# A GNN layer on one core: counting of first rows merged with the graph layer's products, rows' part with two buffers of each kind, x added in the mix layer

## The chip, the cores and the metric

The kernel runs on one core of one Trainium2 chip (trn2). The metric is the device time of one execution in microseconds (us). TensorE is called PE below, its weight loads PEld, VectorE DVE, ScalarE ACT, GpSimd POOL, and SyncE, which here only issues DMAs, SP.

## The reference, cut to what matters

One layer on 6250 nodes of 256 features has three parts. The result of the first two is added to `x`; the third works on that sum.

```python
xn = layernorm(x)
x = x + gnn(xn, src, dst, edge_attr) + mix(xn)
x = x + ffn(layernorm(x), g_edges)      # graph attention as a gate, four experts

def gnn(x, src, dst, edge_attr):
    msg = relu(x[src] + edge_attr @ W_edge + b_edge)      # 100000 edges
    h = (1 + eps) * x + segment_sum(msg, dst)
    h = relu(h @ W1 + b1) @ W2 + b2
    h = (h - mean(h, 0)) * rsqrt(var(h, 0) + 1e-5) * gamma + beta   # over all nodes
    return relu(h)
```

`mix` is linear attention with two layer norms. The graph attention of `ffn` needs its 131072 edges sorted by destination, and for each of the 6250 nodes the position at which its edges begin: its **first row**.

## The kernel before, in words

Nodes are padded to 49 tiles of 128 (`NT`) and handled in 7 steps of 7 tiles (`STEPS`, `ST`; 896 nodes, `SN`). The program is a row of stages; each ends with a barrier of all engines. Every engine has its own list of instructions, in the order in which the code is written, and waits on semaphores.

- `stage_norm` makes `xn`, and its transposed copy `xT_d`, in device memory.
- `stage_edges` runs over 98 groups of 1024 edges. POOL issues 8 indirect DMAs per group, which gather rows of `xn` into three buffers `xg`. PE projects the edge attributes (`pre`), DVE adds the gathered rows (`messages`), ACT rectifies, PE sums by destination with one-hot matrices (`hot`), DVE adds that to `agg`. Two other works are fitted in between: the sort of the attention's edges on DVE (`sort_edges`), and the mix layer (class `Mix`), 4 tiles in every 7 groups. Its methods `sync`, `tensor`, `scalar`, `vector_early` and `vector_late` are called once a group; phase `r` of the seven picks the step. In phase 1, `norm` (L1003 to L1009) finishes the tiles of the step before, in phase 2 SP stores them to `mix_d`.
- `stage_places` counts first rows: for each of the 49 node tiles PE multiplies a matrix `holds` with the high and low parts of the sorted destinations (L795, L796) into one of two PSUM buffers `run`; DVE counts one half of it (L750), ACT the other (L779).
- `stage_gnn` has two blocks. The first takes 7 steps through the two products of the graph layer, in loops on the engines: SP loads a step of `xT_d`, DVE adds it to `agg` (`h0T`, L1410), PE multiplies by `w1` and `w2` (`feature_block`, L1344; 4 pieces of 448 nodes each), ACT takes the pieces out of two PSUM buffers `fm`. Then DVE makes the statistics over all nodes (L1419). The second block, the rows' part, turns each step back to rows (`tb`, L1566), adds `x` (L1605) and `mix_d` (L1608), stores the sum, normalises (L163 to L180), turns the result over (`tp`, L197), stores it, projects it (`gp`, L1579) and makes the attention's logits (L1619 to L1629), which POOL scatters into `starts_d` with 49 indirect DMAs (L1518). There is one buffer for each of `x_in`, `mix`, `x2`, `x3`, `xT` and `hT`.
- `stage_attend` and `stage_output` follow.

Of the kernel before, what the change touches and what calls it, by code (L numbers as in the profile page):

```python
# [232 lines left out]
def sort_edges(pg, dve, ch, loaded, made):  # L233
# [94 lines left out]
    pg.sorted_key = now.bitcast(I32)  # L328
# [323 lines left out]
def stage_places(pg):  # L652

    nc, a = pg.nc, pg.a
    with ExitStack() as st:
        sb = lambda n, s, d=F32: st.enter_context(nc.sbuf_tensor("s_" + n, s, d))  # L660
        pb = lambda n, s, d=F32: st.enter_context(nc.psum_tensor("s_" + n, s, d))
        half = RUN // 2
        nodes = sb("nodes", [P, NPAD])
        back, ahead, wrap = sb("back", [P, P]), sb("ahead", [P, P]), sb("wrap", [P, P])
        beyond, base_f = sb("beyond", [P, 1]), sb("base_f", [P, 1])
        base = sb("base", [P, 1], BF16)
        node_i = sb("node_i", [P, NT], I32)
        node_f, node_h, spare_row = sb("node_f", [P, NT]), sb("node_h", [P, NT]), sb("spare_row", [P, NT])
        dst_i, high_i, low_i = (sb(n, [P, RUN], I32) for n in ("dst_i", "high_i", "low_i"))
        high, low = sb("high", [P, RUN], BF16), sb("low", [P, RUN], BF16)  # L670
        ends, stop, start = sb("ends", [P, 1]), sb("stop", [P, 1]), sb("start", [P, 1])
        holds = sb("holds", [P, NPAD], BF16)
        under = [sb(f"under{i}", [P, half], BF16) for i in range(2)]
        under_a = [sb(f"under_a{i}", [P, half], BF16) for i in range(2)]
        less, signs = sb("less", [P, NT]), sb("signs", [P, NT])
        row_f = sb("row_f", [P, NT])
        run = [pb(f"run{i}", [P, 2, half]) for i in range(2)]
        bases = pb("bases", [P, NT])
        small = pb("small", [P, NT])
        made, places_made, steps = pg.sem("s_made"), pg.sem("s_places_made"), pg.sem("s_steps")  # L680
        ends_ready, start_ready, holds_ready = pg.sem("s_ends_ready"), pg.sem("s_start_ready"), pg.sem("s_holds_ready")
        run_ready, low_free, high_free = pg.sem("s_run_ready"), pg.sem("s_low_free"), pg.sem("s_high_free")
        half_ready, bases_ready = pg.sem("s_half_ready"), pg.sem("s_bases_ready")
        first_ready, next_ready, zeroed = pg.sem("s_first_ready"), pg.sem("s_next_ready"), pg.sem("s_zeroed")
        with nc.Block() as block:
            @block.sync
            def _(sp):
                z = pg.zeros[:, 0:START * GC].unsqueeze(1).to_broadcast([P, NG, START * GC])
                rows = pg.starts_d[0:P * RUN, :].rearrange("(p c) k -> p (c k)", p=P).rearrange("p (r z) -> p r z", z=START * GC)
                sp.dma_start(rows, z).then_inc(zeroed, 16)  # L690
                sp.wait_ge(zeroed, 16)

            @block.gpsimd
            def _(pool):
                nc.gpsimd.iota(nodes[:, :], pattern=[[1, NPAD]], base=0, channel_multiplier=0,
                               allow_small_or_imprecise_dtypes=True).then_inc(made, 1)
                nc.gpsimd.iota(node_i[:, :], pattern=[[P, NT]], base=0, channel_multiplier=1).then_inc(made, 1)
                nc.gpsimd.iota(base_f[:, :], pattern=[[0, 1]], base=0, channel_multiplier=RUN,
                               allow_small_or_imprecise_dtypes=True).then_inc(made, 1)
                nc.gpsimd.iota(pg.low_place[:, :], pattern=[[P, LB]], base=0, channel_multiplier=1,  # L700
                               allow_small_or_imprecise_dtypes=True).then_inc(places_made, 1)
                nc.gpsimd.iota(pg.high_place[:, :], pattern=[[1, HIGH]], base=0, channel_multiplier=0,
                               allow_small_or_imprecise_dtypes=True).then_inc(places_made, 1)
                for t in (back, ahead, wrap):
                    nc.gpsimd.memset(t[:, :], 0.0).then_inc(made, 1)
                nc.gpsimd.memset(beyond[:, :], 0.0).then_inc(made, 1)
                pool.wait_ge(made, 7)

                nc.gpsimd.affine_select(out=back[:, :], in_=back[:, :], compare_op=ALU.not_equal, fill=1.0,
                                        base=1, pattern=[[-1, P]], channel_multiplier=1).then_inc(made, 1)  # L710

                nc.gpsimd.affine_select(out=ahead[:, :], in_=ahead[:, :], compare_op=ALU.not_equal, fill=1.0,
                                        base=-1, pattern=[[-1, P]], channel_multiplier=1).then_inc(made, 1)
# [69 lines left out]
            def _(pe):  # L783
# [4 lines left out]
                for t in range(NT):  # L788
                    if t >= 2:
                        pe.wait_ge(low_free, t - 1)  # L790
                        pe.wait_ge(high_free, t - 1)
# [1607 lines left out]
```

## Time and profile before

| | us |
|---|---|
| median of the 3 runs shown (2947.60 to 2960.54) | 2948.55 |
| the profiled execution | 2956.12 |
| its span, first to last instruction | 2954.4 |
| edge stage, within the span | 220 to 1303 |
| counting of first rows | 1303 to 1382 |
| products and statistics of the graph layer | 1382 to 1504.5 |
| rows' part | 1504.5 to 1664.4 |
| attention and output | 1664.4 to the end |

The page gives busy time by engine over the whole span: PE 78%, DVE 63%, POOL 61%, ACT 30%. Such shares are means over stages with different limits, so they are read stage by stage. In a timeline row the columns are the start, the busy time of the row, engine, line, operation and tiles; a bracket at the end tells how long the engine had stood idle before and who ended that. "PEclk" is the granted clock of PE as a share of 2.4 GHz, so that 0.50 is the lower of its two levels, 1.2 GHz.

### The profile page before, as it was taken

What the parts mean: (1) busy time and instruction counts of PE and PEld (TensorE: products, weight loads), DVE (VectorE), ACT (ScalarE), POOL (GpSimd) and SP (SyncE); (2) the same over time, 40 slices, a digit from 0 to 9 for tenths busy, and PEclk for the clock granted to TensorE, in tenths of its full rate; (3) what the DMA queues carried; (4) which work ended last, traced back from release to release, by engine and by line L of the source; (5) the groups of instructions that cost most, each with busy time, mean ns of one, the idle gap of its engine ahead of it and who ended that gap; (6) DMA issues with size and microseconds to landing.
All of it is one profiled execution on the core that took longest, in us unless ns stands there. A gap on an engine that the chain in (4) does not pass through costs nothing. (4 is left out here: it accounts for less than half of the span.)

```text
span 2954.4 us, 36637 instructions
## 1 busy us (share of the span) xinstructions
PE 2297.1 (78%) x12940; PEld 1844.3 (62%) x12945; DVE 1847.1 (63%) x3944; ACT 875.4 (30%) x1370; POOL 1787.6 (61%) x1732
## 2 busy tenths in 40 slices
PE   5878999999999999957935289999999999975300
PEld 4657788788887778843425266677667766765300
DVE  4527888888888888545156555555555555556477
ACT  2433444444444444415312022222222222210000
POOL 2147777777777777740003577777777777774510
PEclk9989999999999999978965589999999999997555
DMA  8345555555555545520136522323222332221618
GB/s 179 140 149 163 170 160 166 169 167 160 164 163 152 161 148 157 169 80 26 62 113 203 167 60 55 73 67 73 68 60 67 73 67 60 61 65 39 242 49 289
DMA packets 263950, 358.83 MB, mean 121 GB/s; under 512 B 70005, under 2 KB 205922, under 8 KB 263478
## 3 DMA queue, kind: packets, MB, share of 16 engines
q1 hardware_dynamic: 153478, 216.21, 22.2%
q0 software_dynamic: 66624, 111.87, 15.8%
q10 hardware_dynamic: 43632, 27.92, 3.5%
q8 instruction: 130, 2.13, 0.3%
q14 instruction: 86, 0.70, 0.1%
HBM read 269.25 MB, written 86.59 MB: 120 GB/s over the span
## 5 line engine op out<-in xcount | busy, mean ns | idle before, releaser
L1133 POOL DMA_INDIRECT e_xg<-xb_d,src_i x784 | 843.8, 1076 | 267.3 <-issue 242.8
L1890 POOL DMA_INDIRECT a_got<-table_d,order x808 | 788.5, 976 | 264.8 <-issue 245.6
L1263 PE MATMUL e_pre<-e_w_edge,e_eaT 128*128 128x256 f32 x1568 | 399.1, 400 | 62.6 <-DVE e_msg L1193 59.5
L1953 PE MATMUL a_yp<-a_w,a_hT 128*128 128x256 f32 x1568 | 363.4, 391 | 71.4 <-DVE a_y L2036 71.4
L1267 PE MATMUL e_part<-e_hot,e_msg 128*128 128x128 f32 x3136 | 391.5, 276 | 25.9 <-ACT e_msg L1159 24.6
L1267 PEld LDWEIGHTS e_part<-e_hot,e_msg 128*128 128x128 f32 x3136 | 373.9, 192 | 36.9 <-ACT e_msg L1159 31.6
L1953 PEld LDWEIGHTS a_yp<-a_w,a_hT 128*128 128x128 f32 x1568 | 304.6, 196 | 134.1 <-DVE a_y L2036 82.6
L1263 PEld LDWEIGHTS e_pre<-e_w_edge,e_eaT 128*128 128x128 f32 x1568 | 302.2, 202 | 114.9 <-issue 75.4
L1942 PE MATMUL a_hp<-a_xT,a_w 128*128 128x448 f32 x896 | 342.1, 540 | 0.0
L1920 ACT ACTIVATE a_hT<-a_hp,a_b 128x448 f32<-128x448 f32 x224 | 133.7, 635 | 642.0 <-PE a_hp L1942 641.7
L1193 DVE TENSOR_TENSOR e_msg<-e_pre,e_xg 128x1024 f32<-128x1024 f32 x196 | 231.7, 1217 | 100.5 <-PE e_pre L1263 57.4
L1790 PE MATMUL a_bank<-a_table,a_hot 128*128 128x192 bf16 (+1 forms) x2592 | 229.9, 251 | 50.9 <-DVE a_hot L1776 50.9
L1942 PEld LDWEIGHTS a_hp<-a_xT,a_w 128*128 128x128 f32 x896 | 168.1, 190 | 156.1 <-issue 151.2
L1790 PEld LDWEIGHTS a_bank<-a_table,a_hot 128*128 128x128 bf16 x2592 | 224.1, 99 | 57.4 <-DVE a_hot L1776 52.2
L1159 ACT ACTIVATE e_msg<-e_msg 128x1024 f32<-128x1024 f32 x196 | 205.9, 1051 | 107.1 <-DVE e_msg L1193 98.5
L1518 POOL DMA_INDIRECT starts_d<-starts,start_row x49 | 47.0, 960 | 296.4 <-DVEq L1631 283.6
L2036 DVE TENSOR_TENSOR a_y<-a_yp,a_b 128x256 f32<-128x256 f32 x196 | 80.1, 420 | 207.9 <-PE a_yp L1953 207.9
L1154 ACT ACTIVATE e_eaT<-e_tp 128x512 f32<-128x512 f32 x196 | 116.9, 596 | 213.4 <-PE e_tp L1254 195.4
L1801 DVE SCALAR_TENSOR_TENSOR a_masked<-high_place,a_high,a_bank 128x208 f32<-128x208 f32 x216 | 92.9, 430 | 134.7 <-PE a_bank L1790 132.9
L1182 DVE TENSOR_TENSOR e_hot<-place,dst_f 128x1024 f32<-128x1024 f32 x98 | 120.2, 1227 | 30.0 <-DVE agg L1198 28.9
L1254 PE MATMUL e_tp<-ident,e_ea 128*128 128x128 f32 x784 | 125.1, 285 | 14.8 <-DMA e_w_edge<-w_edge 6.7
L1254 PEld LDWEIGHTS e_tp<-ident,e_ea 128*128 128x128 f32 x784 | 100.8, 148 | 36.9 <-issue 14.0
(381 smaller groups left out, 2964.0 us busy)
## 6 DMA issues: line engine op xcount, KB each, us to landing
e_ea<-edge_attr SPq DMA_DIRECT2D x97, 512.0 KB
y_d<-a_y SPq DMA_DIRECT2D x28, 896.0 KB, 4.5
c_y<-y_d SPq DMA_DIRECT2D x28, 896.0 KB, 10.7
a_got<-table_d,order POOLq DMA_INDIRECT x808
e_xg<-xb_d,src_i POOLq DMA_INDIRECT x784
sums_d<-a_scaled SPq DMA_DIRECT2D x32, 384.0 KB
a_lows<-low_d SPq DMA_DIRECT2D x28, 384.0 KB
xn_d<-n_xn SPq DMA_DIRECT2D x7, 896.0 KB, 7.9
```

The costliest lines, as they stand in the source:

```text
L1133: pool.indirect_dma_start(out=xg[g % XG][:, t, :], out_offset=None, in_=pg.xb_d, in_offset=bass.IndirectOffsetOnAxis(ap=pg.src_i[:, g, t:t ...
L1159: nc.scalar.activation(half, half, ACT.Relu).then_inc(relu_done, 1)
L1182: return nc.vector.tensor_tensor(out=out[:, :, :], in0=pg.place[:, :].unsqueeze(1).to_broadcast([P, EB, WIN]), in1=rows.unsqueeze(2).to_br ...
L1193: nc.vector.tensor_tensor(out=msg[g % 2][:, h * EQ:(h + 1) * EQ, :], in0=pre[h][:, :, :], in1=xg[g % XG][:, h * EQ:(h + 1) * EQ, :], op=AL ...
L1254: last = nc.tensor.transpose(tp[:, t, :], ea[g % 2][:, h * EQ + t, :], pg.ident[:, :])
L1263: last = nc.tensor.matmul(pre[q // 2][:, q % 2 * 2 + t, :], eaT[g % 2][:, 2 * q + t, :], w_edge[:, :], start=True, stop=True)
L1267: return nc.tensor.matmul(out[:, h, :], msg[b][:, t, h * P:(h + 1) * P], one_hots[:, t, :], start=(t == 0), stop=(t == EB - 1))
L1790: last = self.nc.tensor.matmul(self.banks[g % 2][:, 0:n], self.hot[:, q, t * P:(t + 1) * P], rows, start=(q == 0 and s == 0), stop=(q == L ...
L1890: pool.indirect_dma_start(out=got[k % 2][:, t, :], out_offset=None, in_=pg.table_d, in_offset=bass.IndirectOffsetOnAxis(ap=pg.order[:, k * ...
L1920: nc.scalar.activation(hT[e % 2][:, f, h * HN:(h + 1) * HN], hp[n % 4][:, :], ACT.Gelu, bias=b1[:, e, f:f + 1]).then_inc(hidden_out, 1)
L1942: last = nc.tensor.matmul(hp[n % 4][:, :], w1[:, e, c, f * P:(f + 1) * P], xT[i % 2][:, c, h * HN:(h + 1) * HN], start=(c == 0), stop=(c = ...
L1953: last = nc.tensor.matmul(yp[(k * ST + j) % 2][:, :], hT[e % 2][:, f, j * P:(j + 1) * P], w2[:, e, f, :], start=(f == 0), stop=(f == FC - 1))
```

## The change

`stage_places` and the first block of `stage_gnn` become one block, `block_places`. Its order on PE is a list of 14 quads, four pieces of one product each (`QUADS`: step 0 of `w1`, then by turns the next step of `w1` and a step of `w2`). From quad 4 on a node tile is counted behind each piece, two behind the fourth. The products use three buffers `fm` instead of two, two `xT`, two `hT`, and `agg` itself takes the sum that was `h0T`. The statistics of a step follow its products. The loops on the engines are unrolled.

```diff
+def quads():
+    order = [(0, 0)]
+    for i in range(STEPS):
+        if i + 1 < STEPS:
+            order.append((0, i + 1))
+        order.append((1, i))
+    return order
+def quad_tiles(q, n):
+    t = (q - TILES_FROM) * QUAD_TILES + n       # TILES_FROM = 4, QUAD_TILES = 5
+    count = 2 if n == 3 else 1
+    return range(t, min(t + count, NT)) if q >= TILES_FROM else range(0)
...
+        @block.sync                              # block_places
+            load(0)
+            load(1)
+            sp.dma_start(rows, z).then_inc(zeroed, 16)
+            for i in range(2, STEPS):
+                sp.wait_ge(h0_ready, i - 1)
+                load(i)
...
+        @block.vector
+            own(0)
+            own(1)
+            run_places()
+            own(2)
+            run_holds()
+            for q, (kind, i) in enumerate(QUADS):
+                if q >= TILES_FROM - 1:
+                    if kind == 0 and i + 1 < STEPS:
+                        own(i + 1)
+                    if kind == 1:
+                        stats_of(i - 1)
+                for n in range(4):
+                    for t in quad_tiles(q, n):
+                        lower(t)
+            stats_of(LAST)
...
+        @block.tensor
+                if q == TILES_FROM:
+                    pe.wait_ge(holds_ready, 1)
...
+                    for t in quad_tiles(q, n):
+                        count(t)
```

The rows' part becomes `block_rows`, with two buffers each of `x_in`, `x2`, `x3` (in the space of `agg`), `xT` and `hT`, four `tb`, two `tp`, two `gp`. The load of `x` and the addition of `mix` are gone: `mix_d` now holds `x` too. SP issues all stores and loads; DVE makes the logits of a step two steps later, between the statistics and the normalising.

```diff
+            load(0)                              # block_rows, SP
+            load(1)
+            for i in range(STEPS):
+                sp.wait_ge(x2_ready, i * NU + NU)
+                sp.dma_start(node_rows(pg.x2_d, i), rows_of(x2[i % 2])).then_inc(x2_stored[i % 2], 16)
+                if i + 2 < STEPS:
+                    load(i + 2)
+                if i >= 1:
+                    store_x3T(i - 1)
+                if i >= 2:
+                    store_table(i - 2)
...
+            for i in range(STEPS):               # DVE
+                add_rows(i)
+                if i >= 2:
+                    logits(i - 2)
+                normal_rows(i)
+            logits(LAST - 1)
+            logits(LAST)
...
+            turn_back(0)                         # PE
+            for i in range(STEPS):
+                if i + 1 < STEPS:
+                    turn_back(i + 1)
+                turn(i)
+                if i > 0:
+                    project(i - 1)
+            project(LAST)
```

In the mix layer, inside the edge stage, SP loads four tiles of `x` for each mix step into the space of `order`, and DVE adds them before the store.

```diff
         if r == 2 and 0 < k <= MIX_STEPS:
             self.store(sp, k - 1)
+        if r == 2 and 0 < k < MIX_STEPS:
+            self.load_x(sp, k)
...
         if r == 1 and 0 < k <= MIX_STEPS:
-            self.norm(dve, ch, 2 * k, self.y[(k - 1) % 2], mix_tiles(k - 1), self.g2, self.be2)
+            n, y = mix_tiles(k - 1), self.y[(k - 1) % 2]
+            self.norm(dve, ch, 2 * k, y, n, self.g2, self.be2)
+            dve.wait_ge(self.x_loaded, k * 16)
+            ch(V.tensor_tensor(out=y[:, 0:n, :], in0=y[:, 0:n, :], in1=self.x[:, 0:n, :], op=ALU.add))
             dve.sem_inc(self.out_ready, 1)
```

PE, counting of first rows, before (the last of the 49 tiles, `run` is the PSUM buffer and `bases` a column of offsets) and the first product behind it:

```order
L795 MATMUL s_run<-s_high,s_holds 128x512
L796 MATMUL s_run<-s_low,s_holds 128x512
L795 MATMUL s_run<-s_high,s_holds 128x512
L796 MATMUL s_run<-s_low,s_holds 128x512
L798 MATMUL s_bases<-s_base,s_holds 128x1
L802 MATMUL s_small<-first_f,s_ahead 128x49
L803 MATMUL s_small<-first_f,s_wrap 128x49
...
L1344 MATMUL g_fm<-g_h0T,g_w 128x448 x2
```

PE at the same work in the changed kernel, from the first quad to the second counted tile (`s_counts` holds `bases` and `small`):

```order
L1517 MATMUL s_fm<-agg,g_w 128x448 x16
L1502 MATMUL s_counts<-s_ends,s_back 128x1
L1520 MATMUL s_fm<-g_hT,g_w 128x448 x8
L1517 MATMUL s_fm<-agg,g_w 128x448 x8
L1520 MATMUL s_fm<-g_hT,g_w 128x448 x2
L1491 MATMUL s_run<-s_high,s_holds 128x512
L1492 MATMUL s_run<-s_low,s_holds 128x512
L1491 MATMUL s_run<-s_high,s_holds 128x512
L1492 MATMUL s_run<-s_low,s_holds 128x512
L1494 MATMUL s_counts<-s_base,s_holds 128x1
L1520 MATMUL s_fm<-g_hT,g_w 128x448 x2
```

The counted tiles moved from ahead of all products to between the pieces of quads 4 to 13.

DVE, one step of the rows' part, before (`g_x` stands for `x2` and `x3`):

```order
L1605 TENSOR_TENSOR g_x<-g_x_in,g_tb 128x512 x3
L1605 TENSOR_TENSOR g_x<-g_x_in,g_tb 128x256
L1608 TENSOR_TENSOR g_x<-g_x,g_mix 128x1792
L163 BN_STATS g_stats<-g_x 128x6 x7
L167 BN_AGGR g_mv<-g_stats 128x2 x7
L169 TENSOR_SCALAR g_rstd<-g_mv 128x7
L171 RECIPROCAL g_rstd<-g_std 128x7
L180 TENSOR_SCALAR g_x<-g_x,g_mv,g_rstd 128x256 x7
L1619 COPY rows<-g_gp 128x7x16
```

And in the changed kernel (`agg` is the space of `x_in`, `x2` and `x3`):

```order
L1677 TENSOR_TENSOR agg<-agg,j_tb 128x512 x3
L1677 TENSOR_TENSOR agg<-agg,j_tb 128x256
L1682 BN_STATS j_stats<-agg 128x6 x7
L1685 BN_AGGR j_mv<-j_stats 128x2 x7
L1687 TENSOR_SCALAR j_rstd<-j_mv 128x7
L1701 COPY rows<-j_gp 128x7x16
L1704 TENSOR_TENSOR j_prod<-rows,g_att_s 128x112
L1706 TENSOR_REDUCE rows<-j_prod 128x7x4
L1709 TENSOR_TENSOR j_prod<-rows,g_att_d 128x112
L1711 TENSOR_REDUCE starts<-j_prod 128x7x4
L1692 RECIPROCAL j_rstd<-j_std 128x7
L180 TENSOR_SCALAR agg<-agg,j_mv,j_rstd 128x256 x7
```

The full-width addition of `mix` is gone, and the five logit instructions of an earlier step moved ahead of the normalising.

## Rows read from the trace of the kernel before

**Rows 1.** Busy time by stretch: stretch, length, engines' busy (instructions), PEclk, DMA share, GB/s.
```profile
220.00:1303.00 1083.00, 986.88 (x6186) 869.58 (x6186) 844.64 (x1312) 464.81 (x643) 827.14 (x767) 0.96 0.51 158
1303.00:1382.00 79.00, 48.95 (x246) 21.91 (x251) 60.48 (x127) 38.16 (x98) 10.32 (x13) 0.85 0.11 34
1382.00:1489.00 107.00, 88.96 (x224) 43.01 (x224) 16.63 (x12) 35.52 (x56) 0.00 (x0) 0.94 0.19 60
1504.50:1664.40 159.90, 78.32 (x392) 68.37 (x392) 81.33 (x233) 31.06 (x49) 47.03 (x49) 0.55 0.53 165
```
**Rows 2.** POOL's gathers: group in the edge stage (busy, mean ns, idle), and min/median/max ns.
```profile
L1133 POOL DMA_INDIRECT e_xg<-xb_d,src_i x767 | 827.1, 1078 | 235.9 <-issue 211.4 <-DVE e_msg L1193 24.4
L1133 POOL DMA_INDIRECT e_xg<-xb_d,src_i x784: 942/949/1990, 198.2 to 1281.9; - x196
```
**Rows 3.** Groups by form, DVE in the edge stage.
```profile
L1182 DVE TENSOR_TENSOR e_hot<-place,dst_f 128x1024 f32<-128x1024 f32 x97 | 119.0, 1227 | 28.9 <-DVE agg L1198 28.9
```
**Rows 4.** Timeline, start of the counting stage.
```profile
1304.28 0.64 SPq L690 DMA_DIRECT2D starts_d<-zeros  x1
...
1310.14 0.85 DVE L726 TENSOR_SCALAR order<-key_a 128x1024 int32<-128x1024 int32 x1
...
1316.30 3.49 DVE L744 TENSOR_SCALAR s_holds<-s_nodes,s_start 128x6272 bf16<-128x6272 f32 x1
1319.82 6.75 DVE L745 SCALAR_TENSOR_TENSOR s_holds<-s_nodes,s_stop,s_holds 128x6272 bf16<-128x6272 f32 x1
```
**Rows 5.** Counting: PE's first product of two tiles in a row; min/median/max ns of DVE's count.
```profile
1334.49 0.38 PE L795 MATMUL s_run<-s_high,s_holds 128*128 128x512 bf16 x1
...
1335.38 0.38 PE L795 MATMUL s_run<-s_high,s_holds 128*128 128x512 bf16 x1
...
L750 DVE TENSOR_SCALAR_CACHE_REDUCE s_under<-s_run,s_node_f x49: 749/750/752, 1328.6 to 1377.2; 128x512 bf16<-128x512 f32 x49
```
**Rows 6.** Timeline, first steps of the graph layer's products.
```profile
1388.11 2.08 DVE L1410 SCALAR_TENSOR_TENSOR g_h0T<-g_xT,g_gain,agg 128x1792 f32<-128x1792 f32 x1 [5.08 <-DMA g_xT<-xT_d]
1390.34 8.95 PE L1344 MATMUL g_fm<-g_h0T,g_w 128*128 128x448 f32 x16 [10.81 <-DVE g_h0T L1410]
...
1400.29 6.28 PE L1344 MATMUL g_fm<-g_hT,g_w 128*128 128x448 f32 x16 [1.00 <-ACTq L1442]
...
1406.40 6.18 PE L1344 MATMUL g_fm<-g_h0T,g_w 128*128 128x448 f32 x16
```
**Rows 7.** Timeline of DVE: statistics, first addition of the rows' part.
```profile
1487.12 14.79 DVE L1419 BATCH_NORM_STATS2 g_bstats<-g_h2T 128x6 f32<-128x448 f32 x28 [18.36 <-ACTq L1449]
...
1512.46 0.69 DVE L1605 TENSOR_TENSOR g_x<-g_x_in,g_tb 128x512 f32<-128x512 f32 x1 [7.22 <-DMA g_mix<-mix_d]
```
**Rows 8.** Timeline, one step of the rows' part, statistics to the next additions.
```profile
1591.61 2.38 DVE L163 BATCH_NORM_STATS2 g_stats<-g_x 128x6 f32<-128x256 f32 x7
...
1591.78 4.41 PE L1579 MATMUL g_gp<-g_wg,g_xT 128*128 128x16 f32 x28 [0.52 <-ACTq L209]
...
1595.61 2.35 DVE L180 TENSOR_SCALAR g_x<-g_x,g_mv,g_rstd 128x256 f32<-128x256 f32 x7
1598.11 0.27 DVE L1619 COPY rows<-g_gp 128x112 f32<-128x112 f32 x1 [0.15 <-DVE g_x L180]
...
1599.56 0.27 DVE L1629 TENSOR_REDUCE starts<-g_prod 128x28 f32<-128x112 f32 x1
1599.68 2.16 ACT L1529 ACTIVATE g_hT<-g_h2T,g_shift,g_scale 128x896 f32 x2 [4.34 <-DMA x3T_d<-g_xT]
...
1605.57 0.69 DVE L1605 TENSOR_TENSOR g_x<-g_x_in,g_tb 128x512 f32<-128x512 f32 x1 [5.74 <-DMA g_mix<-mix_d]
...
1607.71 3.26 PE L197 MATMUL g_tp<-ident,g_x 128*128 128x128 f32 x14
```
**Rows 9.** Timeline, end of the rows' part: last normalising, last scatter.
```profile
1634.97 2.35 DVE L180 TENSOR_SCALAR g_x<-g_x,g_mv,g_rstd 128x256 f32<-128x256 f32 x7
...
1657.26 0.96 POOL L1518 DMA_INDIRECT starts_d<-starts,start_row  x1 [0.30 <-issue]
```

More of the change, by code:

```diff
@@ L327, in sort_edges @@
     ch.wait()
-    pg.sorted_key = now.bitcast(I32)
+    pg.sorted_key, pg.free_keys = now.bitcast(I32), (other.bitcast(I32), spare.bitcast(I32))
 def advance(steps, n):
@@ L832, in __init__ @@
         self.x1 = sb("m_x1", [P, MT, C])
+        self.x = pg.order[:, :].bitcast(F32).rearrange("p (j c) -> p j c", c=C)
         self.sums = [sb(f"m_sums{b}", [P, MT, KC, P + HH]) for b in range(2)]
@@ L876, in load_x1, with load_x @@
         sp.dma_start(self.x1[:, 0:mix_tiles(k), :], self.rows(self.pg.xn_d, k)).then_inc(self.x1_loaded, 16)
+    def load_x(self, sp, k):
+        if k > 0:
+            sp.wait_ge(self.out_ready, k)
+        first, n = k * MT, mix_tiles(k)
+        if first + n < NT:
+            sp.dma_start(self.x[:, :, :], self.rows(self.pg.a["x"], k)).then_inc(self.x_loaded, 16)
+        else:
+            assert n == 1
+            sp.dma_start(self.x[0:N_NODES - first * P, 0, :], self.pg.a["x"][first * P:N_NODES, :]).then_inc(self.x_loaded, 16)
     def store(self, sp, k):
@@ L1370, in load_gnn_weights @@
     return 160
+HALF = NPAD // 2
+TILES_FROM = 4
+QUAD_TILES = 5
+def quads():
[5 more added lines that the diff above has]
+    return order
+QUADS = quads()
+assert (len(QUADS) - TILES_FROM) * QUAD_TILES >= NT
+def quad_tiles(q, n):
+    t = (q - TILES_FROM) * QUAD_TILES + n
+    count = 2 if n == 3 else 1
+    return range(t, min(t + count, NT)) if q >= TILES_FROM else range(0)
+LOW = 9
+LB = 1 << (LOW - 7)
@@ L1373, in stage_gnn @@
 def stage_gnn(pg):
-    nc, a = pg.nc, pg.a
+    nc = pg.nc
     pg.table_d = pg.dram("table_d", [NPAD, ROW]).ap()
@@ L1379, in stage_gnn @@
         sb = lambda n, s, d=F32: st.enter_context(nc.sbuf_tensor("g_" + n, s, d))
[L1380 removed]
         h2T = sb("h2T", [P, KC, NPAD])
[L1382 removed]
+        xT = [sb(f"xT{b}", [P, KC, SN]) for b in range(2)]
+        hT = [sb(f"hT{b}", [P, KC, SN]) for b in range(2)]
         scale, shift = sb("scale", [P, KC]), sb("shift", [P, KC])
[L1384 removed]
@@ L1643 @@
+        with ExitStack() as part:
+            block_places(pg, part, h2T, xT, hT, scale, shift)
+        with ExitStack() as part:
+            block_rows(pg, part, h2T, xT, hT, scale, shift)
 PICK = 512 // (STATE + 1)
```

730 lines of the change are left out of this document (357 added, 373 removed).

## The prediction

> **What bounds the kernel now.** I read first the busy time by stretch, because a share over the whole span mixes stages with different limits. In the edge stage PE is busy 987 of 1083 us, POOL 827 [rows 1]; but the group of POOL's gathers shows 211 us of idle time that only issuing ends, and 24 us that DVE ends [rows 2]. So POOL has 827 + 211 + 24 = 1062 of 1083 us taken up, and paces that stage; PE follows close behind. In the stretches behind it no engine is full: in the counting PE is busy 49 of 79 us, in the products 89 of 107, and in the rows' part no engine above 81 of 160 [rows 1]. There the question is who waits for whom, which the timelines tell. In the counting PE stands until DVE has made `holds`, whose second half alone takes 6.75 us [rows 4]. In the products the first one waits 5.08 us for a load, and the last statistics (14.79 us) begin only when all products are out [rows 6, 7]. In the rows' part DVE's additions wait 5.74 us for a DMA, issued after the store of the only `x2`, and ACT's rectifying waits 4.34 us for the store of the only `xT` [rows 8]. A step takes about 19 us there, from such waits and not from work. The change touches these stretches, 1303 to 1664.4, in all 361 us, and slightly the edge stage.
>
> **Merged block.** It starts where the counting starts, at 1304.3 [rows 4]. The sum goes along PE.
> - First load and `own(0)`: 5.08 + 2.08 us and a hand-off [rows 6], 7.3 us.
> - 14 quads of 16 matmuls. The first runs at the lower clock, 8.95 us, the others start 1400.29 to 1406.40, so 6.1 us apart [rows 6]: 8.95 + 13 x 6.1 = 88.3 us.
> - 49 counted tiles. Two first products in a row start 1334.49 and 1335.38 [rows 5], so a tile is 0.89 us of PE where it waits for no buffer: 43.6 us. The small product at quad 2 adds 0.5 us, an estimate of mine from the idle and start-up around such rows.
> - Does PE wait? Behind `own(0)` and `own(1)` DVE makes the number parts, seven instructions over 1024 columns at 0.85 us or less [rows 4], about 6.6 us with small ones; the third load lies behind the 2.5 MB of zeros in SP's list; then come `own(2)`, 2.08 us, and `holds`, 3.49 + 6.75 us [rows 4]. I get `holds` ready about 33 us into the block; PE reaches quad 4 at 7.3 + 8.95 + 3 x 6.1 + 0.5 = 35 us. So nothing, with 2 us of cover; if the third load is later by 10 us, 8 us are lost. In quads 4 to 13, DVE has per quad five tiles at 0.75 us [rows 5] and 2.1 us of `own` or statistics, 5.9 us, and ACT four pieces at 35.52/56 = 0.63 and five tiles at 38.16/49 = 0.78 [rows 1], 6.4 us, against 6.1 + 5 x 0.89 = 10.5 us of PE. PE is the bound.
> - Behind the last tile: counting it 1 us, statistics of one step 2.1 (4 of the 28 in 14.79 us [rows 7]), aggregate 1, then rows, scale and first rows as now, and the end of the block: 8.3 us in all.
>
> Sum: 7.3 + 88.3 + 0.5 + 43.6 + 8.3 = 148 us, so the rows' part starts at 1452.3 instead of 1504.5: **52 us less**. Of this 14.8 us are statistics that now lie under products, 22 us the wait of the first count for `holds` (1304.3 to 1326.6), the rest the gaps of PE between tiles and quads.
>
> **Rows' part.** Loads and stores have two buffers, so they leave the chain: per step 0.9 MB of `mix_d` in, `x2` and `xT` out, 2.8 MB, about 11 us even at 250 GB/s, with two steps of lead. That rate is from the step shown: from the start of its statistics at 1591.61, when its sum is complete and stored, four transfers of 0.9 MB (two stores, two loads) are through when the wait ends at 1605.57 [rows 8], 3.6 MB in 14 us. What is left of a step has two loops.
> - DVE alone: four additions 2.7 (0.69 each, the last half as long, with gaps); statistics to normalising 1591.61 to 1595.61, 4.0, of which 0.5 waits for the root, now under the logits; logits 1598.11 to 1599.83, 1.75 with a gap; normalising 1595.61 to 1598.11, 2.5 [rows 8]. In all 10.5 us.
> - Through PE: from the normalised rows on turning 3.26, projection 4.41 [rows 8], hand-offs 0.5, logits 1.75, normalising 2.5: 12.4 us. This is at the lower clock, which the stretch has most of the time (PEclk 0.55 [rows 1]). The projection of a step whose PE had the higher clock takes near 3.3 us, and then DVE's loop is the longer one.
>
> PE would be busy 11 of 12.4 us, more than the half it is now, so I expect the higher clock part of the time and take 11.3 us a step. The first normalising ends 14.5 us after the start: before, the first addition waited 7.22 us for two loads [rows 7]; now it needs one, as the product's first did with 5.08 us [rows 6], so 5.4 with its issue, then 2.7 + 4.0 + 2.4 us of the DVE work above. The second step adds 8.9 (no logits yet), five more add 11.3 each: 79.9 us to the last normalising. The tail grows, since the logits of the last two steps come behind it: projection of step 5 and its logits 9.7 us, then 14 scatters of 1.26 us back to back (17.7 us), 0.96 and 0.30 idle each [rows 9], then 6.2 us to the next stage, as now from 1658.2 [rows 9] to 1664.4 [rows 1]: 33.6 us, where before it was 1664.4 - (1634.97 + 2.35) = 27.1. Together 113.5 us against 159.9: **46 us less**.
>
> **Mix layer.** The addition of `x` is 13 DVE instructions of 128 x 1024, two operands in SBUF, of 1.23 us as the one-hot of the same shape [rows 3], and 13 loads of 0.5 MB. DVE has room (845 of 1083 us), but the stage is POOL's. POOL's gather takes 949 ns at the median and 1078 ns in the mean [rows 2]: 767 x 0.129 = 99 us are lost to something that lengthens single gathers. Spread over all 845 us of DVE that is 0.12 us per us of DVE, so 13 x 1.23 x 0.12 = 2 us; laid wholly on the 97 one-hots it is 1.02 us for each such instruction, 13 us. I take 6 us, between the two. A lower bound of 0 stands too, since PE's and DVE's own waits can cover it. The trace shows POOL slowed in part of the cases only; the Trainium skill (SBUF — State Buffer, Who interferes with whom) says that a DVE instruction with two SBUF inputs and a GpSimd instruction that reads SBUF block each other fully. By that rule each addition would cost POOL its whole 1.23 us, 16 us in all, and 10 us would come off the gain; that is the second rival.
>
> **Sum.** -52 - 46 + 6 = -92 us. The profiled execution, 2956.1 us, would become 2864. It lies 7.6 us above the median of the runs shown; that median, 2948.55, becomes **2857**.
>
> **Rivals.**
> 1. *The rows' part is paced by transfers or hand-offs.* Against: two buffers of each kind, two steps of lead. For: all transfers now stand in one SP list, where the store of `xT` and the table wait in front of the next `x2`; DMA share is 0.53 already [rows 1]. At 15 us a step, five steps cost 18 us more: about 2875.
> 2. *POOL is held for the whole of each addition.* 16 us instead of 6, and a few more if DVE comes so late in phase 1 that POOL waits for it: 2867 to 2872.
> 3. *The change doesn't make a pipeline of the rows' part.* If the waits on alternating buffers still close a loop through the store, a step stays near 19 us, and only the merged block and the addition count: -52 + 6, minus little: about 2900.
> 4. *Slower: PE stays at the lower clock in the merged block.* The work there is 84 us of products and 44 us of counting at the higher clock. The rows show the first quad at 8.95 us instead of 6.1 [rows 6]; both old stretches had PEclk 0.85 and 0.94 [rows 1], with gaps. If waits of PE for `fm` and `run` in the new order kept it at 1.2 GHz, 128 us would be added, and the kernel would stand at 2985. It turns from gain to loss when over 92 us of that work run at the lower level. Against it: PE should wait for little there.
>
> **How the numbers follow.** A measurement of this kernel tells a change of about 0.5% (15 us) from none. Chances: the forecast 0.64, rival 1 0.14, rival 2 0.10, rival 3 0.06, rival 4 0.04, and 0.02 for losses elsewhere that cancel the gain. The forecast and the first three are faster by over 0.5%: 0.94, of which I give 0.01 back to each of the other outcomes for costs that no row shows: 0.92 faster, 0.03 same, 0.05 slower. Range: below, additions at 0 to 2 us, DVE's 10.5 us a step and a slightly shorter start make 2838; above, 13 to 16 us for the additions, 14 us a step and a late third load make 2857 + 10 + 13 + 8 = 2888. This takes in rivals 1 and 2 and leaves out 3, 4 and the rest.
>
> **What would show it.** In the changed profile: the first instruction of the attention near 1572 (1664 - 92, all within the span); in the merged block PE busy over 85% with PEclk near 0.95; `holds` done before quad 3 ends; the rows' part near 114 us with steps of 10.5 to 12.5 us and no DVE wait for `mix_d` after the first; 14 scatters back to back at the end. The edge stage should be 0 to 16 us longer, with POOL still without waits for DVE. Wrong would be: steps of the rows' part that end in waits for stores, PE at half clock in the merged block, or an edge stage longer by more than 16 us.

## The result and the profile after

The changed kernel took 2868.1 us in the median (2865.35 to 2876.39), beside 2951.77 for the kernel before on the same chip: 0.9716 of it, 95% interval 0.9696 to 0.9736. Run a second time beside other kernels it stood at 0.969 (0.9676 to 0.9703), 2865.7 us. The forecast was 2857 us within 2838 to 2888, a gain of 92 us; the runs show 84 and 93. So direction, place and size are right. The profiled execution took 2868.46 us with a span of 2866.7.

Busy time by stretch of the changed kernel, in the columns of [rows 1]: edge stage, merged block, rows' part, and attention with output.

```profile
220.00:1301.00 1081.00, 985.67 (x6184) 868.05 (x6182) 857.88 (x1322) 464.06 (x642) 827.60 (x765) 0.96 0.53 163
1302.00:1451.00 149.00, 134.36 (x475) 64.66 (x475) 85.56 (x173) 73.81 (x155) 4.56 (x13) 0.95 0.19 61
1451.50:1570.40 118.90, 74.62 (x392) 68.52 (x392) 65.12 (x226) 29.88 (x49) 47.17 (x49) 0.59 0.55 168
1570.40:2866.00 1295.60, 949.05 (x5166) 720.27 (x5166) 737.84 (x1984) 226.90 (x323) 843.20 (x858) 0.87 0.34 91
```

The two stretches of counting and products were 79 and 107 us with PE busy for 49 and 89 [rows 1]; with the parts between them they took 200 us, from the first transfer behind the edge stage at 1304.28 to the first load of the rows' part. Now it is one block of 149 us in which PE is busy for 134, nine tenths. The rows' part shrank from 159.9 to 119 us. The edge stage has 13 us more of DVE work (857.88 against 844.64), and its stretch is 1081 us against 1083.

The timeline of the merged block: its start (DVE's `own`, PE's first two quads, `holds`, PE's quad 4) and, near its end, PE's piece and tile and DVE's last statistics.

```profile
1307.52 2.08 DVE L1357 SCALAR_TENSOR_TENSOR agg<-g_xT,g_gain,agg 128x1792 f32<-128x1792 f32 x1 [5.08 <-DMA g_xT<-xT_d]
1309.66 14.00 PE L1517 MATMUL s_fm<-agg,g_w 128*128 128x448 f32 x32 [9.53 <-DVE agg L1357]
...
1320.29 2.08 DVE L1357 SCALAR_TENSOR_TENSOR agg<-g_xT,g_gain,agg 128x1792 f32<-128x1792 f32 x1 [2.35 <-DMA g_xT<-xT_d]
...
1327.85 6.88 DVE L1396 SCALAR_TENSOR_TENSOR s_holds<-s_nodes,s_stop,s_holds 128x3136 bf16<-128x3136 f32 x2
...
1335.75 1.67 PE L1520 MATMUL s_fm<-g_hT,g_w 128*128 128x448 f32 x4
...
1437.84 1.75 PE L1520 MATMUL s_fm<-g_hT,g_w 128*128 128x448 f32 x4
...
1440.32 1.75 PE L1520 MATMUL s_fm<-g_hT,g_w 128*128 128x448 f32 x4
...
1443.64 2.15 DVE L1364 BATCH_NORM_STATS2 s_bstats<-g_h2T 128x6 f32<-128x448 f32 x4
```

`holds` is ready at 1334.73, and PE comes to quad 4 at 1335.75: the cover that the forecast put at 2 us is 1 us. From then on a piece of a quad and a tile take 2.48 us together (1437.84 to 1440.32), and only 4 of the 28 statistics are left behind the last tile, 2.15 us instead of 14.79 [rows 7].

In the rows' part the timeline of DVE and PE shows the first addition, two normalisings with the logits between them, and the projections of a shorter and a longer step.

```profile
1458.28 1.88 DVE L1677 TENSOR_TENSOR agg<-agg,j_tb 128x512 f32<-128x512 f32 x3 [6.22 <-DMA agg<-mix_d]
...
1490.06 3.47 PE L1651 MATMUL j_gp<-g_wg,g_xT 128*128 128x16 f32 x28
...
1493.57 0.27 DVE L1701 COPY rows<-j_gp 128x112 f32<-128x112 f32 x1 [1.14 <-PE j_gp L1651]
...
1495.67 2.35 DVE L180 TENSOR_SCALAR agg<-agg,j_mv,j_rstd 128x256 f32<-128x256 f32 x7
...
1501.36 5.99 PE L1651 MATMUL j_gp<-g_wg,g_xT 128*128 128x16 f32 x28
...
1507.39 0.28 DVE L1701 COPY rows<-j_gp 128x112 f32<-128x112 f32 x1 [3.66 <-PE j_gp L1651]
...
1509.50 2.35 DVE L180 TENSOR_SCALAR agg<-agg,j_mv,j_rstd 128x256 f32<-128x256 f32 x7
```

No addition behind the first waits for a DMA, where the old one stood 5.74 us [rows 8]. What DVE waits for now is PE's projection. The same steps by stretch, from normalising to normalising:

```profile
1484.40:1495.70 11.30, 9.73 (x61) 8.85 (x59) 9.26 (x33) 4.20 (x7) 6.78 (x8) 0.65 0.83 249
1495.70:1509.50 13.80, 11.65 (x55) 10.99 (x54) 9.24 (x32) 4.20 (x7) 6.73 (x8) 0.50 0.87 280
1509.50:1519.60 10.10, 8.22 (x61) 7.28 (x59) 9.20 (x33) 4.21 (x7) 6.79 (x8) 0.84 0.59 186
1519.60:1533.40 13.80, 9.38 (x43) 8.74 (x42) 9.24 (x33) 2.27 (x5) 6.72 (x8) 0.50 0.53 162
```

The length of a step follows PEclk: 13.8 us where the whole step has the lower level (0.50, 1.2 GHz), 10.1 where most of it has the higher. DVE's work is 9.2 us in each.

### The profile page after: what moved, and what is told of

Same layout as the page of the kernel before. It is cut to its first block and busy times, and to the rows that moved or that the text cites. A ratio compares the mean times of both kernels' runs of the same rounds, so it can differ in the third digit from the quotient of the medians.

```text
span 2866.7 us, 36159 instructions
## 1 busy us (share of the span) xinstructions
PE 2290.4 (80%) x12945; PEld 1844.0 (64%) x12945; DVE 1839.4 (64%) x3954; ACT 874.2 (30%) x1370; POOL 1784.9 (62%) x1732
## 6 DMA issues: line engine op xcount, KB each, us to landing
c_y<-y_d SPq DMA_DIRECT2D x28, 896.0 KB, 10.1
```

## The experiments

Each kernel is the changed one with one edit, if nothing else is said, and times are set against the kernel before on the same chip. For lengths of the rows' part and the merged block I take the time between the first transfers of two stages. By that measure the rows' part of the changed kernel took 119.4 us in the first profile and 116.5 in the second, the merged block 148.9 and 149.3. Four experiments below hold the same code for the rows' part (the rows' part alone, the two on the addition of x, and the last one), and in these six profiles it took 116.5 to 119.4 us; the merged block, wherever its code is the same, took 148.9 to 150.3. Differences smaller than these spreads show nothing.

**One part at a time.**

```diff
-        block_places(...)
+        stage_places(pg); pg.end_stage(); products as before
```

> The counting stage and the products as two stages again, as in the kernel before; the rows' part with two buffers and the x added in the mix layer stay. Theory (the three parts add up): the rows' part is worth what its two stretches show, 159.9 to 118.9 us, so -41, and the addition of x costs between -2 and +3 us in the edge stage: about 2911 us (2905 to 2917), with the rows' part again 117 to 121 us long. Rival (the rows' part profits from the merged block in front of it, which leaves other loads and another clock): less than 30 us gained, over 2920.

```diff
-        block_rows(...)
+        rows' part as before, loading x; no load_x, no addition of x in the mix layer
```

> Only the merged block; the rows' part is that of the kernel before, with one buffer of each kind, and nothing adds x in the edge stage. Theory: 201.6 us of counting and products become 149, so -52 us: about 2900 us (2895 to 2905), the rows' part again near 160 us. Rival (the parts don't add up, and part of the merged block's gain belongs to the new rows' part that can start earlier on its loads): less than 45 us gained.

The first stood at 0.9864 (0.9849 to 0.988) of 2955.58 us, 40 us less, with a rows' part of 117.8 us; the second at 0.9827 (0.9811 to 0.9842), 51 us less, with a merged block of 149.4. Theory holds: the parts add up to 91 us, and each has its gain without the other.

**The changed kernel again**, for its spread and that of the attention.

> The changed kernel once more, as the reference for the three kernels beside it: 0.97 to 0.974 of the kernel before. The stretch from the first transfer of the attention to the end was 1290.0 us before and 1295.9 after, and 1291.3, 1291.4, 1294.0 and 1294.2 us in four kernels whose attention is the same code. Theory (spread from run to run): here it lies anywhere from 1290 to 1297. Rival (the change itself makes the attention 6 us longer): again 1295 to 1297.

From the first transfer of the attention to the end it took 1291.8 us here. Over all profiles of this study this stretch, always the same code, lies between 1290.0 and 1295.9. The first profile of the changed kernel is the upper end of that spread and the one of before the lower: the 6 us between them are no effect of the change.

**What the addition of x costs.**

```diff
-                mix.load_x(sp, 0)
...
-            ch(V.tensor_tensor(out=y[:, 0:n, :], in0=y[:, 0:n, :], in1=self.x[:, 0:n, :], op=ALU.add))
```

> As changed, but the mix layer's output is left without x: 13 loads of 0.5 MB and 13 additions of 128 x 1024 are taken out of the edge stage, so x is missing in what the kernel gives. Theory: the gathers' mean stood at 1076 ns before and 1080 ns after, so the addition costs at most 3 us: 2865 to 2869 us, the last addition into agg within 3 us of 1300.6. Forecast's value: 6 us less, 2862. Rival (POOL is held for the whole of each addition): 16 us less, about 2852.

0.9695 (0.9678 to 0.9711), the same as with x (0.969 and 0.9716). In the four profiles of this study without the addition (this one, the kernel before, the merge alone, and the one further below with x in the rows' part) the stage behind the edges began at 1300.04 to 1306.38, on average 1303.9; in nine with one addition at 1302.39 to 1307.29, on average 1305.2. So one addition costs about 1 us, less than the spread. To see its price it was multiplied:

```diff
-            ch(V.tensor_tensor(out=y[:, 0:n, :], in0=y[:, 0:n, :], in1=self.x[:, 0:n, :], op=ALU.add))
+            for op in (ALU.add, ALU.subtract, ALU.add, ALU.subtract, ALU.add):
+                ch(V.tensor_tensor(out=y[:, 0:n, :], in0=y[:, 0:n, :], in1=self.x[:, 0:n, :], op=op))
```

> As changed, but the mix layer adds x, takes it off, adds it, takes it off and adds it again: five DVE instructions of two operands in SBUF for each of the 13 additions, 52 more of 1.2 us, 64 us of DVE work in the edge stage. It multiplies by four what one addition costs. Theory (POOL isn't held, since the gathers' mean rose from 1076 to 1080 ns only): the edge stage 0 to 12 us longer. Forecast's 6 us for 13: 24 us longer. Rival (POOL is held for the whole of each): 64 us longer, the gathers' mean near 1160 ns.

0.9926 (0.9904 to 0.9948), 2929.46 us, and the merged block began at 1365.41: some 60 us later. Theory had 0 to 12 us and missed; the rival's size came true, but not by its mechanism. The group of POOL's gathers in the edge stage, first of the changed kernel, then with five operations (columns as in [rows 2]):

```profile
L997 POOL DMA_INDIRECT e_xg<-xb_d,src_i x765 | 828.2, 1083 | 234.5 <-issue 210.8 <-DVE e_msg L1057 23.8
```

```profile
L998 POOL DMA_INDIRECT e_xg<-xb_d,src_i x769 | 831.7, 1082 | 292.5 <-issue 215.4 <-DVE e_msg L1058 77.0
```

A gather takes 1083 and 1082 ns in the mean, so what grew is not the gathers: POOL's wait for DVE's `e_msg`, which frees the buffer of the gathered rows, went from 23.8 to 77.0 us. The 53 us more over 12 full steps of the mix layer are 4.4 us a step, for four operations of 1.22 us: nearly all of their time lands on POOL.

Does DVE hold a gather at all? Three gathers and the DVE instructions beside them in the changed kernel: a `messages` addition (one operand in PSUM), a sum of the mix layer, and the addition of x (both with two operands in SBUF).

```profile
373.44 1.22 DVE L1057 TENSOR_TENSOR e_msg<-e_pre,e_xg 128x1024 f32<-128x1024 f32 x1 [2.60 <-PE e_pre L1127]
373.61 0.94 POOL L997 DMA_INDIRECT e_xg<-xb_d,src_i  x1 [0.30 <-issue]
...
375.80 1.23 DVE L881 TENSOR_TENSOR e_m_sums<-e_m_sums,e_m_x 128x1024 f32<-128x1024 f32 x1 [1.13 <-ACT e_m_sums L842]
376.11 1.74 POOL L997 DMA_INDIRECT e_xg<-xb_d,src_i  x1 [0.30 <-issue]
...
389.74 1.22 DVE L888 TENSOR_TENSOR e_m_sums<-e_m_sums,order 128x1024 f32<-128x1024 f32 x1
390.04 1.75 POOL L997 DMA_INDIRECT e_xg<-xb_d,src_i  x1 [0.30 <-issue]
```

It does. The first gather takes its 0.94 us; the others last until 0.82 us behind the end of the DVE instruction that they began in. In the whole edge stage of the kernel before, of 127 gathers that began within a `messages` addition none took over 1.0 us; of 88 that began within a one-hot (two operands in SBUF) 81 did, 1.35 us in the mean, and 85 ended 0.81 to 0.83 us behind it. Each of the 12 full additions of x holds one gather, in all nine profiles that have it, for 6.8 to 8.8 us together. And the 784 gathers together take 842.5 to 844.5 us in the four profiles without the addition and 846.6 to 849.2 in the nine with it. With five additions in a row only the first holds a gather:

```profile
400.07 6.26 DVE L889 TENSOR_TENSOR e_m_sums<-e_m_sums,order 128x1024 f32<-128x1024 f32 x5
400.37 1.75 POOL L998 DMA_INDIRECT e_xg<-xb_d,src_i  x1 [0.30 <-issue]
...
402.42 0.95 POOL L998 DMA_INDIRECT e_xg<-xb_d,src_i  x1 [0.30 <-issue]
```

The additions follow one another every 1.25 us and so do the gathers, so the two fall into step: each gather behind the first begins just before an addition ends, and needs no more than its 0.95 us. That is why the mean gather didn't grow with five.

On DVE's side a single addition finds room. The waits of DVE for PE's sums (us in total, times, longest; from 300 to 1200 us) without the addition, and in the changed kernel:

```profile
DVE agg L1057 <- PE e_part L1126: 22.3, 12, 3.5
```

```profile
DVE agg L1062 <- PE e_part L1131: 10.0, 12, 2.2
```

Twelve waits are each about 1.0 us shorter, of the 1.22 us that an addition takes (22.3 to 22.7 us in the four profiles without it, 9.6 to 10.0 in the nine with one). Five additions are longer than the longest of these waits, 3.5 us, and then POOL waits for its buffer.

**Why a step of the rows' part took 19 us.** Three edits each put back one thing that the old part had.

```diff
             rectify(0)
-            rectify(1)
             for i in range(STEPS):
                 act.wait_ge(var_ready, i + 1)
                 nc.scalar.activation(std[:, :], rstd[:, :], ACT.Sqrt).then_inc(std_ready, 1)
+                if i >= 1:
+                    act.wait_ge(x3T_stored[(i - 1) % 2], ((i - 1) // 2) * 16 + 16)
+                if i + 1 < STEPS:
+                    rectify(i + 1)
...
-                if i + 2 < STEPS:
-                    rectify(i + 2)
```

> As changed, all buffers double, but ACT's list in the rows' part is that of the kernel before: behind the root of a step it waits until the store of the transposed rows of the step before has landed, and only then rectifies the next step. Theory (the 19 us of the old step came mostly from this wait: copies, store, rectify, turn back, turn, copies are a loop): the store took 7 to 9.6 us from its issue to the end of ACT's wait in the kernel before; with 2.2 for rectifying, 3.3 for turning back, 3.3 for turning and 0.5 for the copies a step is 15 to 18 us instead of 12, five or six steps, 15 to 35 us more, and the rows' part is 130 to 150 us long. Rival (the old step came from the transfers of rows, and ACT's list doesn't matter once these have two buffers): within 4 us of the changed kernel.

0.9794 (0.9778 to 0.9811), and the rows' part took 142.9 us, 24 to 26 more. The timeline of one step:

```profile
1483.68 1.44 DVE L1678 TENSOR_TENSOR agg<-agg,j_tb 128x512 f32<-128x512 f32 x2 [7.90 <-PE j_tb L1630]
...
1488.95 0.36 SPq L1562 DMA_DIRECT2D x3T_d<-g_xT  x1
...
1497.29 2.16 ACT L1602 ACTIVATE g_hT<-g_h2T,g_shift,g_scale 128x896 f32<-128x896 f32 x2 [7.51 <-DMA x3T_d<-g_xT]
```

Issued at 1488.95, the store is through when ACT rectifies at 1497.29, and then PE turns back what DVE has been waiting for. Theory holds: steps of 13 to 21 us, three of five about 17, with two buffers of everything.

```diff
-                sp.dma_start(rows_of(x_in[i % 2]), node_rows(pg.mix_d, i)).then_inc(in_ready[i % 2], 16)
+                sp.dma_start(rows_of(x_in[0]), node_rows(pg.mix_d, i)).then_inc(in_ready[i % 2], 16)
...
-                if i + 2 < STEPS:
-                    load(i + 2)
+                if i + 1 < STEPS:
+                    load(i + 1)
```

(and `x2[0]` for `x2[b]`)

> As changed, but the rows' part has one buffer for the mixed rows that come in and one for the summed rows, as the kernel before; the transposed rows, the normalised rows and the banks keep two. A load is then issued behind the store of the step before, and the additions wait for both. Theory (the second buffers of the loads are what took DMA out of the step): DVE has 7.9 us between the additions of two steps; two transfers of 0.9 MB issued together, with the store of the transposed rows behind them, take 7 to 11 us by the forecast's 250 GB/s; so the additions end in a wait for DMA again, steps of 12 to 15 us, 0 to 15 us more in all. Rival (with one load instead of two, one buffer is enough and the old 19 us came from the order of the engines' queues): steps as in the changed kernel, 11 to 12 us, the same time within 3 us.

0.9716 (0.9693 to 0.9738), and the rows' part 123.7 us, 4 to 7 more. DVE waits for the load again in three steps, by 1.84, 2.62 and 1.51 us:

```profile
1481.76 2.22 DVE L1676 TENSOR_TENSOR agg<-agg,j_tb 128x512 f32<-128x512 f32 x4 [2.62 <-DMA agg<-mix_d]
```

The others wait for the projection as before. Theory has the wait, the rival is nearer in size.

```diff
+                load_rows(sp, x_own[i % 2], a["x"], i, in_ready[i % 2])
...
+                ch(V.tensor_tensor(out=rows_of(x_in[b]), in0=rows_of(x_in[b]), in1=x_own[b][:, :, :], op=ALU.add))
```

> As changed, but x is added in the rows' part again (one more load of 0.9 MB and one more addition of 128 x 1792 a step, with two buffers of their own) and not in the mix layer. Theory (in the slow steps the addition lies beside the projection, in the fast ones it is on DVE's loop): 2 us for each of two or three fast steps, 1 to 2 us for the first load, in all 4 to 8 us more in the rows' part; the edge stage as before. Rival 1 (the transfers become the bound, 3.6 MB a step at 250 GB/s, 14.4 us): 12 to 18 us more. Rival 2 (nothing, all of it hidden): within 2 us.

0.9727 (0.971 to 0.9743), and the rows' part 127.9 us, 8 to 11 more: 2 us of DVE in the shorter steps, and a first addition that waits 8.11 us for its two loads instead of 6.22. Theory had 4 to 8.

Put side by side, 25 us for ACT's wait, 6 for the buffers of the rows and 10 for x make 41 us, the whole of the part's gain of 40 to 43. They were put back one at a time, and three things were not put back by themselves (the later logits, the unrolled loops, the other second buffers), so that the sum fits so well is partly luck; the order of size isn't.

**Why some steps are longer than others.** First more work for PE alone:

```diff
-                    for q in range(q0, q0 + nq):
+                    for q in [*range(q0, q0 + nq)] * 2:
                         last = nc.tensor.transpose(tb[u][:, (q - q0) * P:(q - q0 + 1) * P],
```

> As changed, but PE turns each step of the rows' part back twice, with the same results: 14 transposes more a step, while what DVE and ACT have to do stays. Theory (PE has the lower clock in the slow steps because it is idle for part of them): with more to do it keeps the higher clock more of the time, granted clock of the rows' part from 0.59 to over 0.75, steps of 10 to 11.5 us instead of 12.1 in the mean, 3 to 8 us less in all. Rival (the grant doesn't follow what PE does): the clock stays near 0.59, and PE's own work at the lower clock, 2 x 3.25 + 3.3 + 6.0, makes a step of 15.8 us: 15 us more.

0.9668 (0.9652 to 0.9684), 2861.49 us beside 2865.7 for the changed kernel on the same chip. By stretch, the rows' part:

```profile
1456.50:1566.00 109.50, 70.27 (x490) 66.38 (x490) 65.12 (x226) 29.61 (x49) 47.18 (x49) 0.75 0.60 183
```

With 98 transposes more (490 instead of 392 instructions) PE is busy for less time, 70.27 us instead of 74.62 and 71.79 in the two profiles of the changed kernel, with PEclk at 0.75 instead of 0.59 and 0.63; steps take 10.1 to 11.8 us, and the part is 7 to 10 us shorter. In the six profiles of the same rows' part PE is busy 71.3 to 75.4 us with PEclk 0.57 to 0.63, so the one profile here lies outside them on every count; the whole time (4 us less) lies within the noise. Theory holds: given more to do, PE had the higher clock for more of the time, and DVE waited less for the projection. Why one step has it and the next not is left open: the second profile of the changed kernel had 11.3, 13.4, 13.2, 10.1 and 10.1 us in the places of 11.4, 11.3, 13.8, 10.1 and 13.8.

Then the projection was taken out of DVE's way:

```diff
+                if i > 0:
+                    project(i - 1)
                 turn(i)
-                if i > 0:
-                    project(i - 1)
```

> As changed, but in the rows' part PE projects step i-1 before it turns step i, not after: the projection then lies beside DVE's statistics. Theory (the step is set by a chain from the normalised rows through turning and projecting to the logits, and it is longer than forecast where PE has the lower clock): the two slow steps of 13.9 us shorten to PE's own work of about 12.6 us, the others to DVE's 10 to 10.5, so 2 to 8 us less to the last normalising; the tail loses one projection, about 8 us (from 34.7 to 27). Together 10 to 16 us less: 2852 to 2858. Rival (the steps are paced by transfers in SP's list): only the tail gets shorter, 8 us, and DVE's waits in the steps end in a DMA.

A miss: 0.9709 (0.9696 to 0.9722), no gain. Steps took 11.9 to 14.8 us, not shorter than before, and the tail fell to 29.2 us; the rows' part came to 120.6. The timeline of PE, ACT and DVE in one of them:

```profile
1485.00 3.31 PE L1641 MATMUL j_tp<-ident,agg 128*128 128x128 f32 x14
...
1488.69 2.15 ACT L1602 ACTIVATE g_hT<-g_h2T,g_shift,g_scale 128x896 f32<-128x896 f32 x2
...
1490.74 0.20 ACT L1609 ACTIVATE j_std<-j_rstd 128x7 f32<-128x7 f32 x1
1490.89 2.24 PEld L1629 LDWEIGHTS j_tb<-ident,g_hT 128*128 128x128 f32 x14 [2.97 <-ACT g_hT L1602]
1490.90 2.64 PE L1629 MATMUL j_tb<-ident,g_hT 128*128 128x128 f32 x14 [2.58 <-ACT g_hT L1602]
1490.97 0.20 DVE L1692 RECIPROCAL j_rstd<-j_std 128x7 f32<-128x7 f32 x1 [4.03 <-ACT j_std L1609]
```

On ACT the copies wait for the turn, which is now late; the rectifying stands behind the copies, and the next root behind that. DVE waits 4.03 us for a root of 0.20 us, and PE 2.58 us for the rectified step. Neither of the two theories had ACT's list in it. So the rectifying was moved as well:

```diff
                 nc.scalar.activation(std[:, :], rstd[:, :], ACT.Sqrt).then_inc(std_ready, 1)
+                if i + 2 < STEPS:
+                    rectify(i + 2)
...
-                if i + 2 < STEPS:
-                    rectify(i + 2)
```

> The projection of step i-1 ahead of the turn of step i on PE, and on ACT the rectifying of step i+2 right behind the root of step i, ahead of the copies. With the projection alone moved, ACT's order was in the way: copies wait for the turn, rectifying is behind the copies, the next root behind that, and DVE stood 4.0 us for the root while PE stood 2.6 us for the rectified step. Theory (that was all): steps of 10.3 us where PE has the higher clock and 12.6 (3.25 + 3.3 + 6.0) where it has the lower, 11.5 in the mean instead of 12.1 to 13, and the tail near 27 us instead of 34.7: 9 to 15 us less than as changed. Rival (PE's lower clock sets every step at 12.6 us or more): only the tail is gained, 5 to 8 us.

0.9643 (0.963 to 0.9656), 2852.8 us: 13 us less than as changed on the same chip, and the fastest version of this study. Two of its steps by stretch, of five alike:

```profile
1488.00:1498.10 10.10, 7.94 (x59) 7.48 (x58) 9.18 (x32) 4.33 (x8) 6.83 (x8) 0.83 0.97 277
1498.10:1508.20 10.10, 7.96 (x58) 7.49 (x57) 9.20 (x33) 4.36 (x8) 6.80 (x8) 0.83 0.98 287
```

Each step takes 10.1 us, 9.2 of it DVE's work; the rows' part is 103.7 us long and its tail, from the last normalising on, 30.2 instead of 35.1. The projection now runs right behind the turning back, at the higher clock (3.20 us), and lies beside DVE's statistics. Theory holds: the steps are shorter and more even than it had them, the tail is 3 us longer than its 27.

**Does the interleaving itself matter?**

```diff
-                    for t in quad_tiles(q, n):
-                        count(t)
+            pe.wait_ge(holds_ready, 1)
+            for t in range(NT):
+                count(t)
```

(and the same on DVE and ACT)

> As changed, but in the merged block all 49 counted tiles come behind the 14 quads instead of between them. Theory (most of the gain is that products run while DVE makes the number parts, and that no tile waits for its buffer is the smaller part): the tiles go at the kernel before's period, 48.6 us over 48 tiles or 1.01 us, instead of 0.89; the block becomes 3 to 7 us longer (152 to 156 us instead of 149). Rival A (interleaving is what keeps PE's clock or its buffers): 15 us longer or more. Rival B (the tiles' period is PE's own, and order doesn't matter): within 1 us.

0.9708 (0.9692 to 0.9724), and a merged block of 150.6 us, 0.3 to 1.7 us longer than with the tiles between the products. Theory had 3 to 7 us and missed; rival B, about 1 us, came true. By stretch, products, then tiles:

```profile
1304.80:1402.00 97.20, 88.86 (x235) 44.69 (x236) 45.64 (x56) 37.10 (x60) 4.28 (x13) 0.95 0.29 93
1402.00:1455.40 53.40, 44.98 (x235) 20.08 (x239) 40.84 (x118) 36.81 (x95) 0.00 (x0) 0.98 0.00 1
```

PE does wait for its buffers among the tiles (45 of 53.4 us busy), but all 28 statistics are out of the way by then. So nearly all of the 52 us comes without putting tiles between the products. It has to lie in what else the merge changed: DVE's number parts and `holds` now run beside the products, the statistics too, and PE goes from one quad to the next in one list with three buffers `fm`. How much each of these gives, no run separates.

## Why the prediction was right

**Merged block, -52 us: right.** The block took 149 us where the sum had 148, and without the other parts it gained 51. The first product came 7.1 us after the start (7.3 in the sum), quad 4 at 33.2 (35), the tail behind the last tile took 8.5 (8.3). The tiles cost 0.89 us each as [rows 5] said; the quads between them 6.36 instead of 6.1. Rival 4 (PE at the lower clock, +128 us) had no part in it: PEclk 0.95. As the last experiment shows, the gain comes from merging the two stages; the order in which tiles and products alternate gives 2 us of it at most.

**Rows' part, -46 us: right in kind, 3 to 6 us too much.** Terms of the first profile: 15.1 us to the end of the first normalising (14.5 in the sum), 8.7 to the second (8.9), 12.1 a step from there (11.3; 11.6 in the second profile), and a tail of 35.1 (33.6). The loop through PE was named rightly, but its projection was mis-sized: 4.41 us was taken from [rows 8] as its time at the lower clock. In that row's stretch PEclk was 0.72, between the levels:

```profile
1591.78:1596.20 4.42, 4.41 (x28) 4.30 (x28) 3.87 (x18) 0.21 (x1) 0.00 (x0) 0.72 0.85 289
```

At the lower level it takes 5.99 us, and 3.20 at the higher. The lower level's price stood in the profile of before, one step earlier:

```profile
1572.82 6.15 PE L1579 MATMUL g_gp<-g_wg,g_xT 128*128 128x16 f32 x28 [0.58 <-ACTq L209]
```

With 5.99 the forecast's own loop is 3.26 + 5.99 + 0.5 + 1.75 + 2.5 = 14.0 us, near the 13.8 of the slow steps. The tail was too short by the same error: there the two projections follow one another at the lower clock, and DVE waits 9.37 us for the first of them:

```profile
1539.06 11.97 PE L1651 MATMUL j_gp<-g_wg,g_xT 128*128 128x16 f32 x56
...
1545.09 0.28 DVE L1701 COPY rows<-j_gp 128x112 f32<-128x112 f32 x1 [9.37 <-PE j_gp L1651]
```

DVE's loop, 10.5 us in the sum, is 10.1. That the waits for stores were what made 19 us is shown by putting ACT's back (25 us). That the second buffers of rows made it is true to a smaller part (6 us). Rival 1 (paced by transfers, 15 us a step) and rival 3 (no pipeline) are excluded: behind the first step no DVE wait ends in a DMA, though the DMA share is 0.87 in a slow step.

**Mix layer, +6 us: right in kind, too large for the stage.** The forecast took the 99 us by which single gathers exceed the median for something that DVE's instructions cause, laid it on the 97 one-hots at 1.02 us each at most, and counted what a gather loses as lost to the stage. The cause is there: an addition of x holds the gather that begins within it (1.35 to 1.95 us instead of 0.95). But a one-hot costs the gathers beside it about 0.37 us, some 36 of the 99 us; the addition costs the 784 gathers about 4 us in all; and the stage ends about 1 us later in the mean, which is less than the spread. So the term was oversized where it set gather time equal to stage time. Rival 2, the whole 1.23 us of each addition and 16 us in all, fails on its size, though its afterthought (DVE so late that POOL waits) is what five operations did. The Trainium skill (SBUF — State Buffer, Who interferes with whom) says that a DVE instruction with two SBUF inputs and a GpSimd instruction that reads SBUF block each other fully. The trace agrees for the gathers, which last until the DVE instruction has ended; that DVE is held in its turn is not seen here, its additions keep their 1.22 to 1.23 us.

**The total.** Of the 87.7 us between the two spans, 52 are the merged block, 40 the rows' part, 2 the earlier end of the edge stage, and 6 go back in the attention; the last two are spread from run to run. The forecast's 2857 lies 9 to 11 us below the measured medians, but the kernel before, too, stood at 2951.77 and 2958.26 beside them and not at 2948.55; by the ratios it would have become 2865 and 2857. The two errors, 3 to 6 us too little for the rows' part and about 5 too much for x, go opposite ways and nearly cancel; that part of the agreement is luck. The lower end of the range, 2838, is not worked out in full: additions at nothing and 10.5 us a step give 2857 - 6 - 4 = 2847, and the 9 us that are left stand as "a slightly shorter start", without a row.

## What to carry to other kernels

A duration read from a row holds for the clock that PE had in it: look for the same instructions at both levels before a sum is built on one of them. Where several engines pass a step round, ask of each list which short instruction stands behind a long wait: here a wait for a store in front of the rectifying cost 25 us, a root of 0.2 us behind the rectifying cost all that an earlier projection would have gained, and the second buffers of the rows cost only 4 to 7 us to give up. And a cost that is multiplied to be seen can become another cost: five additions in a row held no more gathers than one did, and the price that showed was room that DVE had run out of. Look for the single instruction beside the one that it is said to hold, in the trace, and read the waits of the multiplied run, not its time alone.

## What the runs showed of the hardware

More work made PE faster: with 98 transposes more in the rows' part PE's busy time was 70.27 us with a granted clock of 0.75 (one profile), where six profiles without them have 71.3 to 75.4 us and 0.57 to 0.63. The same 28 matmuls of a projection took 3.20 us at the higher level and 5.99 at the lower.

POOL's gathers of 128 rows take 0.95 us, and 0.30 us lie between two of them. One that begins within a DVE instruction of 128x1024 with two operands in SBUF lasts until 0.81 to 0.83 us behind that instruction's end (85 of 88 beside the one-hots of the kernel before); beside the same addition with one operand in PSUM none of 127 is lengthened.
